# First chunk's global scores by fp32 products of queries that are padded with zeros, without stack transfers

### What is the reference?

```python
# hidden: (2, 1024, 128); H = 16 heads, KVH = 4, HD = 8, LAT = 32, WIN = 32
def global_latent_attn(x, wq, w_kv_down, w_k_up, w_v_up, wo):
    q = split_heads(x @ wq, H)
    latent = x @ w_kv_down
    k, v = split_heads(latent @ w_k_up, KVH), split_heads(latent @ w_v_up, KVH)
    q, k = qk_norm(rope(q, 1e6)), qk_norm(rope(k, 1e6))
    return merge_heads(sdpa(q, repeat_kv(k), repeat_kv(v), causal)) @ wo
# local_gqa_attn: the same with wk, wv of its own, base 1e4, mask 0 <= i - j < 32
y = x + global_latent_attn(rmsnorm(x, norm1_w), ...)
y = y + local_gqa_attn(rmsnorm(y, norm2_w), ...)
x = layernorm(x + y)
# ternary weights: clip(round(W / (mean(abs(W)) + 1e-5)), -1, 1)
x = layernorm(x + relu(x @ Wq1.T + b1) @ Wq2.T + b2)
```

### What does the change do?

The scores of G0 are computed as the local ones are: keys are repeated for the four heads of their group and transposed, queries are evacuated four times with a scale of ones and zeros (`QX.G0` on VectorE, `QY.G0` on ScalarE), and the products are plain fp32. `QD0.G0`, `QD1.G0` and `QA.G0` are gone. The split keys of G0 are still made, later (`N4.G0`, `Q1.G0`, `Q1E.G0`, `KD.G0`), since the queries of G1 need them. The stack numbers shift. The mean and threshold of the ternary weights (`GM`, `T1`, `T2`) and their evacuations stand at other places, the latter on ScalarE; GpSimd's constants for the second batch and for the local part come later; many other tokens change their place by a little. The dummy products at the start change from 4, 23 and 4 to 8, 2 and 21.

```diff
     "pe": """
-        I.4 WD X.G0 WU P0.G0 P1.G0 X.G1 D.23 K.G0 Q0.G0 Q1.G0 P0.G1 P1.G1 D.4 s s a s a s a s K.G1 a s Q0.G1 s a Q1.G1 a s GM
-        a s a s T1 a s T2 a s X.G2 a s a W.L0 s a s P0.G2 a s a s P1.G2 a s a s X.L0 a s a s a s a s P0.L0 a s P1.L0 a s s a a
-        s a K.G2 s a s Q0.G2 a s Q1.G2 a s a s a s a s a s a s X.G3 a s K.L0 s P0.G3 a s P1.G3 a s a Q0.L0 s a a s W.L1 a s
-        X.L1 a s a s K.G3 s a Q0.G3 s Q1.G3 a s P0.L1 a s P1.L1 a s s a s W.L2 a s a W.F0 s a a s a a s a K.L1 s a s Q0.L1 s a
-        a s X.F0 a s X.L2 a s P0.L2 a s H0.F0 s a a s a H1.F0 s a H2.F0 s a H3.F0 s a Y0.F0 s a Y1.F0 s a Y2.F0 s Y3.F0 a s a
...
+        I.8 WD X.G0 WU I.2 P0.G0 P1.G0 X.G1 D.21 K.G0 Q0.G0 P0.G1 P1.G1 s Q1.G0 a s s a s K.G1 a s Q0.G1 a Q1.G1 s X.G2 a s
+        P0.G2 a s a P1.G2 s a s GM a s a s T1 a s a T2 s a K.G2 s a s Q0.G2 a s Q1.G2 a s W.L0 a s a X.L0 s P0.L0 a s P1.L0 a
+        s a s a s a s a s a s a s a s a s a s a s a s a s a s K.L0 s X.G3 s a a s P0.G3 a s P1.G3 a s a Q0.L0 s a a s a s K.G3
+        s a a s W.L1 a s Q0.G3 s Q1.G3 a s X.L1 a s a P0.L1 s a s P1.L1 s a a s a W.F0 s a a s a W.L2 s a K.L1 s a Q0.L1 s s a
+        X.F0 s a a s H0.F0 a s H1.F0 a s H2.F0 a s a H3.F0 s a Y0.F0 s a Y1.F0 s a Y2.F0 s a Y3.F0 s a s X.L2 a s a s P0.L2 a
...
     "act": """
-        XE.G0 M.G0 XE.G1 SQ0.G0 SQ1.G0 GN.G0 KE.G0 Q0E.G0 QA.G0 WS SQ0.G1 e e e e SQ1.G1 e e GN.G1 e e e e e Q0E.G1 e e e e e
-        e e e e e e e e XE.G2 e e e e e e e e e e e e e e e e SQ1.G2 e e e e XE.L0 e e SQ0.G2 e e GN.G2 e e e e SQ1.L0 e e e e
-        e e e e e e e e e e SQ0.L0 e e e e GN.L0 e e XE.G3 e e e e SQ0.G3 e e e e e e SQ1.G3 e e GN.G3 e e e e XE.L1 e e e e e
...
+        XE.G0 M.G0 XE.G1 SQ0.G0 SQ1.G0 GN.G0 KE.G0 QY.G0 e e SQ0.G1 Q1E.G0 WS SQ1.G1 e e GN.G1 e e e e e Q0E.G1 e e e XE.G2 e
+        e SQ0.G2 e e e e SQ1.G2 e e e e GN.G2 e e T1E e e T2E e e e e e e e e e e e e XE.L0 e e e e SQ0.L0 e e e e SQ1.L0 e e
+        e e e e e e e e e e e e e e e e e e GN.L0 e e e e e e e e XE.G3 e e e e SQ0.G3 e SQ1.G3 e e GN.G3 e e e e e e e e e e
...
     "dve": """
-        WDE WQ.0 WUE R0.G0 R1.G0 N1.G0 N2.G0 N3.G0 N4.G0 M.G1 Q1E.G0 R0.G1 R1.G1 WQ.1 HR N1.G1 N2.G1 N3.G1 KE.G1 N4.G1 M.G2 u
-        Q1E.G1 TW T1E T2E u T.L0 WE.L0 M.L0 R0.G2 R1.G2 R0.L0 N1.G2 R1.L0 u N2.G2 N3.G2 N4.G2 KE.G2 M.G3 Q0E.G2 Q1E.G2 N1.L0
-        N2.L0 N3.L0 KE.L0 R0.G3 u R1.G3 T.L1 QX.L0 QY.L0 N1.G3 WE.L1 u N2.G3 M.L1 N3.G3 KE.G3 N4.G3 Q0E.G3 Q1E.G3 R0.L1 u
...
+        WDE HR WQ.0 WUE R0.G0 R1.G0 N1.G0 N2.G0 N3.G0 QX.G0 R0.G1 N4.G0 R1.G1 M.G1 WQ.1 N1.G1 N2.G1 N3.G1 KE.G1 N4.G1 M.G2
+        Q1E.G1 u R0.G2 R1.G2 N1.G2 TW u N2.G2 T.L0 N3.G2 N4.G2 KE.G2 M.G3 Q0E.G2 Q1E.G2 WE.L0 M.L0 R0.L0 R1.L0 N1.L0 u N2.L0
+        N3.L0 KE.L0 R0.G3 u R1.G3 T.L1 N1.G3 QX.L0 N2.G3 QY.L0 u N3.G3 KE.G3 N4.G3 WE.L1 M.L1 Q0E.G3 Q1E.G3 u T.L2 u R0.L1 u
...
     "pool": """
-        LC VS.G0 m m m m m m m m VS.G1 m m m m m m m m m m m m XA.L0 m m m m m m m m m m VS.G2 m m m m m m m m m VS.L0 m m m m
...
+        VS.G0 m m m m m m VS.G1 m m m m m m m m m m m m m m LC VS.G2 XA.L0 m m m m m m m m m m m m m m m VS.L0 m m m m m m m m
...
     "sp": """
-        KD.G0 QD0.G0 QD1.G0 KD.G1 QD0.G1 QD1.G1 MD KD.G2 QD0.G2 QD1.G2 SH.L0 KD.G3 QD0.G3 QD1.G3 SH.L1 ST.F0 SH.L2 SH.L3a
-        SH.L3b ST.F1 ST.F2a ST.F2b ST.F3a ST.F3b
+        KD.G0 KD.G1 QD0.G1 QD1.G1 MD KD.G2 QD0.G2 QD1.G2 SH.L0 KD.G3 QD0.G3 QD1.G3 SH.L1 ST.F0 SH.L2 SH.L3a SH.L3b ST.F1
+        ST.F2b ST.F2a ST.F3a ST.F3b
...
-STACK_SLOT = {"G0": 0, "G1": 1, "L0": 2, "G2": 0, "L1": 3, "G3": 1, "L2": 2, "L3": 3}
+STACK_SLOT = {"G0": 2, "G1": 1, "L0": 3, "G2": 0, "L1": 2, "G3": 1, "L2": 3, "L3": 2}
 
 ORDER = {engine: text.split() for engine, text in ORDER.items()}
 UNITS_BY_FILL = FILL_UNITS.split()
@@ -198,7 +198,7 @@
             bank = banks[i % len(banks)]
             before = taken[bank]
             seen[bank] += 1
-            taken[bank] += 2 if token[:4] == "Q0.L" else 1
+            taken[bank] += 2 if token[:4] == "Q0.L" or token == "Q0.G0" else 1
             steps = STEPS if at > last else LAST_IN_THIRD + 1 if at > third else 0
             table[token] = (bank, seen[bank], before, taken[bank], steps)
         if at < first:
@@ -238,6 +238,8 @@
 CHAINS = [t.split(".")[1] for t in ORDER["pe"] if stage_of(t) == "X"]
 PREP_CHAINS = [c for c in CHAINS if c[0] in "GL"]
 GLOBAL_CHAINS = [c for c in CHAINS if c[0] == "G"]
+
+PLAIN = [c for c in PREP_CHAINS if c[0] == "L" or c == "G0"]
 FFN_CHAINS = [c for c in CHAINS if c[0] == "F"]
 FFN_CHUNKS = list(dict.fromkeys(c[:2] for c in FFN_CHAINS))
 O_CHAINS = [t.split(".")[1] for t in ORDER["dve"] if stage_of(t) == "T"]
@@ -305,12 +307,14 @@
         q_stack = [sb(f"q_stack{i}", [P, GROUP, CHUNK], F32R if i < 2 else F32) for i in range(4)]
         k_stack = {"G": pair("k_stack_g", [P, SEQ], F32R), "L": pair("k_stack_l", [P, WIN + SEQ])}
         head_rows = sb("head_rows", [P, GROUP])
+        h_t = sb("h_t", [P, FF // P, CHUNK])
+
+        k_first = h_t[:, 0, :]
         probs = [sb(f"probs{i}", [P, 2, BANK]) for i in range(RING)]
         acc_t = pair("acc_t", [P, 16, 32])
         sums_inv = sb("sums_inv", [P, 32])
         z, xs = pair("z", [P, CT, D]), pair("xs", [P, CT, D])
         stats, moments = sb("stats", [P, CT, 6]), pair("moments", [P, CT, 2])
-        h_t = sb("h_t", [P, FF // P, CHUNK])
         ident = sb("ident", [P, P])
         ones = sb("ones", [P, P])
         one_hot = sb("one_hot", [P, BANK], BF16)
@@ -434,7 +438,7 @@
                 c = int(chain[1])
                 b, first, tiles = c // 2, first_tile(chain) % KT, n_tiles(chain)
                 if kind == "KD":
-                    bank, _, _, total, _ = SIDE[f"K.{chain}"]
+                    bank, _, _, total, _ = SIDE[f"Q1.{chain}" if chain in PLAIN else f"K.{chain}"]
                     sp.wait_ge(read[bank], total)
                     for r in range(2):
                         at = first * P
@@ -475,14 +479,16 @@
             link(nc.gpsimd.memset(ident[:, :], 0.0))
             nc.gpsimd.affine_select(out=ident[:, :], in_=ident[:, :], compare_op=ALU.not_equal, fill=1.0,
                                     base=0, pattern=[[-1, P]], channel_multiplier=1).then_inc(ident_made, 1)
-            for b in range(BATCH):
+            nc.gpsimd.memset(ones[:, :], 1.0).then_inc(consts, 1)
+
+            def global_values(b):
                 for v in (v_even, v_odd):
                     ins = nc.gpsimd.memset(v[b][:, :, :, :], 0.0)
                 link(ins)
                 for v, col in ((v_even, HD), (v_odd, 2 * HD + HD)):
-                    ins = nc.gpsimd.memset(v[b][:, :, :, col:col + 1], 1.0)
-                if b == 0:
-                    nc.gpsimd.memset(ones[:, :], 1.0).then_inc(consts, 1)
+                    nc.gpsimd.memset(v[b][:, :, :, col:col + 1], 1.0)
+
+            global_values(0)
 
             def local_constants():
                 nc.gpsimd.memset(one_hot[:, :], 0.0)
@@ -520,6 +526,7 @@
                 kind = stage_of(token)
                 chain = token.split(".")[-1]
                 if kind == "LC":
+                    global_values(1)
                     local_constants()
                 elif kind == "m":
                     s = next(step_of_mask)
@@ -590,16 +597,19 @@
                     b_, o_, _, _, _ = SIDE[f"H3.{old}" if old[0] == "F" else last_projection(old)]
                     engine.wait_ge(filled[b_], o_)
                 dst = x_t[i][:, 0:width]
+            elif what == "K" and chain == "G0":
+                dst = k_first[:, 0:width]
             elif what == "K" and chain[0] == "L":
                 at = WIN + (first_tile(chain) % KT) * P
                 dst = k_stack["L"][int(chain[1]) // 2][:, at:at + width]
             elif what[0] in "KQ":
                 n = GLOBAL_CHAINS.index(chain)
-                stacked = k_stacked if what == "K" else q_stacked
-                if n:
-
-                    engine.wait_ge(stacked[GLOBAL_CHAINS[n - 1]][int(what[1:] or 0)], 16 * (2 if what == "K" else 4))
-                dst = (turned_k if what == "K" else turned_q[int(what[1])])[:, 0:width]
+                keys = what == "K" or chain in PLAIN
+                stacked = k_stacked if keys else q_stacked
+                if n and (keys or GLOBAL_CHAINS[n - 1] not in PLAIN):
+
+                    engine.wait_ge(stacked[GLOBAL_CHAINS[n - 1]][int(what[1:] or 0)], 16 * (2 if keys else 4))
+                dst = (turned_k if keys else turned_q[int(what[1])])[:, 0:width]
             elif what[0] == "H":
                 f = int(what[1])
                 for old in ffn_before(chain, 1):
@@ -836,11 +846,11 @@
                 elif kind in ("N2", "N3", "N4"):
 
                     i, n, tiles, part = parity(chain, PREP_CHAINS), PREP_CHAINS.index(chain), n_tiles(chain), int(kind[1]) - 3
-                    what = "K" if part < 0 else f"Q{part}"
-                    turned = [c for c in PREP_CHAINS[:n] if f"{what}.{c}" in SIDE]
```

(85 more changed lines are left out.)

### What does the profiler show before the change?

The page is one execution under the profiler, slowest core; times in us unless marked ns, Lnnn a source line. Parts: engine busy times, 40 slices in busy tenths (PEclk is TensorE's granted clock), DMA queues, the critical chain, the costliest instruction groups (busy, mean ns, idle before and its releaser), DMA issues.

```text
span 260.3 us, 6528 instructions
## 1 busy us (share of the span) xinstructions
PE 216.1 (83%) x2455; PEld 117.8 (45%) x2455; DVE 163.5 (63%) x523; ACT 194.1 (75%) x282; POOL 90.4 (35%) x196
## 2 busy tenths in 40 slices
PE   5965875999877977798897989999987789759890
PEld 3953242443233323344554334324455565647780
DVE  1786397156209813789959882511378989988845
ACT  4226888399999999898879999998787564575441
POOL 8810376302151115865900186100265130701200
PEclk9998599599999999999999999999999999999997
DMA  6507016100000170100161010000001100020011
GB/s 167 155 15 191 0 42 147 37 3 0 0 3 0 35 169 0 29 16 3 42 142 25 0 39 3 1 3 0 3 13 30 43 4 4 25 57 3 0 45 40
DMA packets 12352, 9.95 MB, mean 38 GB/s; under 512 B 3648, under 2 KB 9280, under 8 KB 12320
## 3 DMA queue, kind: packets, MB, share of 16 engines
q1 hardware_dynamic: 11728, 9.18, 14.6%
q10 hardware_dynamic: 592, 0.34, 0.5%
HBM read 2.09 MB, written 1.05 MB: 12 GB/s over the span
## 4 chain that ended last, share of the span: by engine, by line
PE 55%; ACT 15%; DVE 13%; issue 10%; POOL 3%; DMA 2%; SPq 1%; ACTq 1%; DVEq 0%
PE ps L1059 19%; ACT probs L663 13%; PE ps L1027 8%; PE ps L1155 5%; PE ps L1147 5%; PE ps L1066 4%; PE ps L1138 3%; PE ps L1123 3%; PE ps L1019 3%; PE ps L1055 2%; POOL probs L534 2%; DMA q_stack<-turned_q 1%; DMA w_raw_g<-in_L_attn_g_wq 1%; DVE acc_t L751 1%; PE ps L1011 1%
## 5 line engine op out<-in xcount | busy, mean ns | idle before, releaser
L663 ACT ACTIVATE probs<-ps 128x1024 f32<-128x1024 f32 x160 | 153.0, 1030 | 26.1 <-PE ps L1027 16.2
L534 POOL TENSOR_SCALAR_AFFINE_SELECT probs<-probs 128x256 f32<-128x256 f32 (+1 forms) x112 | 50.5, 469 | 81.3 <-ACT probs L663 80.3
L1059 PE MATMUL ps<-probs,v_even 128*32 128x512 f32 (+3 forms) x384 | 41.0, 515 | 9.5 <-POOL probs L534 5.4
L1027 PE MATMUL ps<-q_stack,k_stack_g 32*128 32x512 f32 (+3 forms) x384 | 37.9, 427 | 7.6 <-ACT probs L663 5.6
L1059 PE MATMUL ps<-probs,v_odd 128*32 128x512 f32 (+3 forms) x384 | 40.7, 512 | 2.1 <-POOL probs L534 1.6
L1027 PEld LDWEIGHTS ps<-q_stack,k_stack_g 32*128 32x128 f32 x384 | 17.3, 192 | 48.5 <-ACT probs L663 41.5
L808 DVE COPY v_raw<-ps 128x64 f32<-128x64 f32 x16 | 3.5, 221 | 27.7 <-PE ps L1123 27.7
L1059 PEld LDWEIGHTS ps<-probs,v_even 128*32 128x32 f32 x384 | 9.3, 111 | 21.7 <-ACT probs L663 13.7
L1059 PEld LDWEIGHTS ps<-probs,v_odd 128*32 128x32 f32 x384 | 10.2, 111 | 15.8 <-issue 9.9
L1155 PEld LDWEIGHTS ps<-w2q,h_t 128*128 128x128 f32 x128 | 15.3, 191 | 3.8 <-issue 2.9
L1155 PE MATMUL ps<-w2q,h_t 128*128 128x128 f32 x128 | 16.7, 280 | 0.2 <-ACT h_t L619 0.2
(11 more groups left out here) (129 smaller groups left out, 341.9 us busy)
## 6 DMA issues: line engine op xcount, KB each, us to landing
q_stack<-turned_q SPq DMA_DIRECT2D x30, 128.0 KB, 2.4
x<-in_L_attn_hidden SPq DMA_DIRECT2D x4, 256.0 KB, 4.1
k_stack_g<-turned_k SPq DMA_DIRECT2D x8, 128.0 KB, 2.4
v_shift<-v_turn SPq DMA_DIRECT2D x3, 192.0 KB, 2.4
out<-x SPq DMA_DIRECT2D x2, 256.0 KB, 2.5
out<-x SPq DMA_DIRECT2D x4, 128.0 KB, 1.8
w1n<-in_L_ffn_W SPq DMA_DIRECT2D x1, 256.0 KB, 2.8
w2n<-in_L_ffn_W SPq DMA_DIRECT2D x1, 256.0 KB, 3.0
```

The lines of the kernel that those rows point to most:

```text
L534: ins = nc.gpsimd.affine_select(out=blk, in_=blk, compare_op=ALU.is_ge, fill=0.0, base=0, pattern=[[0, len(run)], [1, P]], channel_multipl ...
L663: nc.scalar.activation(probs[step % RING][:, :, :], ps[:, bank:bank + 2, :], ACT.Exp, scale=SCALE)\
L1027: ins = nc.tensor.matmul(ps[:, banks[g], at:at + width], k[rows[g], kt * P:(kt + 1) * P], q[rows[g], 2 * unit.part + h, q0:q0 + width], st ...
L1059: ins = nc.tensor.matmul(ps[rows, unit.bank, q0:q0 + width], (v_even, v_odd)[h][b][:, kt, g, :], p[:, g % 2, at:at + width], start=first a ...
```

### How fast was the old version?

| what | value |
|---|---|
| time, median of 3 runs | 261.25 us |
| profiled execution, its own time | 262.02 us |
| its span in the profile | 260.3 us |
| granted TensorE clock, mean | 0.967 |
| TensorE busy | 216.1 us (83%) |
| ScalarE busy | 194.1 us (75%) |
| VectorE busy | 163.5 us (63%) |
| GpSimd busy | 90.4 us (35%) |

### What did the forecast say?

The prediction took the waits before the first score, then TensorE, over nine tenths busy from 50 us, as the bound. Saved 4.1 us, added 5.6, about 5 of it absorbed: minus 3.5, so 257.8 us, range 254.5 to 262.0.

### Faster or slower?

New time over old: 1.031, so slower.

The changed kernel takes 270.31 us (median of 4 runs, 268.38 to 271.29), the kernel before 262.03 us (4 runs, 260.65 to 263.0). The ratio is 1.031, with a 95% interval of 1.023 to 1.039: slower by 3%. The profiled execution took 270.38 us, its span is 268.5 us.

A forecast was written before the change was run, and what follows sets the result against it.

The forecast's parts named there:

- The first score comes at 19.2 us, 4.1 us earlier: Start of the kernel: transfers behind the keys' split give way to small operations, transposes and evacuations; first score near 19.2 us.
- The two evacuations: Scaled evacuations on VectorE before the first score, each at about the 0.69 us of the evacuation they resemble.
- the eight small operations: VectorE operations that replace part of the transfers before the first score, estimated at 1.8 us.
- A plain fill costs 1.07 us instead of 0.51, ten of them 5.6 us: First chunk's scores on TensorE: plain fp32 fills priced like value-product fills at full clock, plus 5.6 us.
- The clock stays up in the first chunk: TensorE, 24 to 50 us: with the transfer wait gone, a higher clock, worth up to 2.6 of 6.06 us busy.
- Idle time and clock take about 5 of the 5.6 us: First chunk on TensorE: idle time and the better clock should absorb about 5 us of the added work.
- From 50 us on TensorE is over nine tenths busy: From 50 us to the end: the first chunk's saving is carried through, and nothing there is made cheaper.
- The strongest way to a slower kernel: First chunk: clock falls as before, 7.9 us against 4.1 gained, nothing absorbed, 265 us; slower by over 1% had chance 0.15.

### Why was the prediction wrong?

The forecast was 257.8 us, faster by over 1%; measured were 270.31 us against 262.03. **The main cause is the new order of the work in the second part of the kernel, not the new way of computing the scores.** With the plain scores and the old order the kernel took 263.02 us (ratio to before 1.002, 0.998 to 1.007). With the new order and the old scores, transfers included, it took 274.07 us. With the plain scores, and the new order only up to the 75th of the 160 exponentials, it took 263.15 us, as the kernel before.

- *The first score comes at 19.2 us, 4.1 us earlier, and ahead of the keys' split nothing changes.* The time is right (19.08 instead of 23.29 us), partly by luck, as two misses cancel. The two evacuations took 1.41 us as forecast, but the eight small operations took 2.12 us instead of 1.8. And VectorE began them at 14.53 us, where it began that work at 15.10 before: one small operation ahead of them took 0.17 us instead of 1.06, as GpSimd no longer fills its constants beside it, and that outweighs a start 0.3 us later in this kernel.
- *A plain fill costs 1.07 us instead of 0.51, ten of them 5.6 us.* Nearly right: 1.14 us, so 6.3 us for ten. TensorE's busy time rose by 6.4 us.
- *The clock stays up in the first chunk.* Right in the profiled execution: 1.00 from 24 to 50 us, where it was 0.77 on the mean (0.57 to 32 us, 1.00 to 40, 0.75 to 50). It is not sure for every execution: two variants of the kernel with the same start had it at half for 3.4 us near 23 us.
- *Idle time and clock take about 5 of the 5.6 us.* Mis-sized. From the 1st to the 51st exponential the kernel needed 63.21 us instead of 59.49, so 3.7 us of the added 6.3 were not absorbed, and they ate the 3.6 us by which the exponentials began earlier. At the 51st both kernels stand alike, at 83.46 and 83.31 us. With this term right, the forecast would have been "no difference", which is what the plain scores in the old order measured in the time. (In that kernel's profile 1.8 us were not absorbed by the 51st, and the lead that was left was lost from the 152nd to the 160th.)
- *From 50 us on TensorE is over nine tenths busy, so what the first chunk saves is carried to the end; the ternary weights' work only moves.* This step failed, and it is the one that turned no gain into a loss of 8 us. It put the rewritten lists of all engines at nothing, as if the change touched the first chunk only. The nine tenths were also read from one row, 50 to 80 us; in the kernel before TensorE is busy for 88.18 of the 100 us from 50 to 150 and for 31.61 of the 40 us from 200 to 240. The profile after loses 3.7 us from the 118th to the 126th exponential, 0.9 and 1.2 us in the next two pieces, and 2.2 us behind the last.
- *The strongest way to a slower kernel was a clock that falls in the first chunk.* It did not fall there. It fell later: from 161.4 us for 3.4 us, from 209.2 for 3.4 and from 239.9 for 6.8.

What happens at the first of the late places is shown by taking it out and by putting it in. VectorE squares a tile ahead of the evacuations of the second local chunk's queries, which begin 1.8 us later than before (156.93 and 155.11 us). TensorE has one fill of value products less in its list between the transposes of these queries and those that need the bank of the evacuations. It waits 1.84 us for them with ready products behind it, and then runs at half clock. Putting these few tokens into the old order brought the wait and the half clock back (13.00 us instead of 9.53 for eight exponentials). With them the kernel took 265.36 us, and with the new order of the tail alone 265.38 us; the kernel before took 263.47 us beside these two, and 262.16 beside the 263.02 us of the old order. So the ratios to the kernel before, which rise from 1.002 to 1.009 with either, are the fair measure: some 1.8 us each, of the 7.6 us (1.002 to 1.031) between the old and the new order with plain scores. The intervals (from 1.005 and 1.003 up, against 1.007 at most) just overlap. The middle's share was smaller in the time than in its stretch, as the last pieces, which the clock also moves, gave some back.

Not settled is the rest, some 4 us if the two add up. About 0.9 us of it has a place: from the 126th to the 152nd exponential every one of the five profiled kernels with the new second part needs 32.36 or 32.37 us, and every one of the five others 31.44 or 31.45, those with the middle or the tail alone among them. So this piece comes with the order between those two places, whatever the clock did elsewhere, but no run put that order in alone. What remains was not taken apart; the profiles differ there mainly in where the clock falls.

Nor can one token be blamed for the loss: with the squares moved behind the evacuations in the whole change, the stop went (9.89 instead of 13.21 us), but the kernel still took 270.15 us. Its profiled execution lost the time at 23 and 105 us to a fallen clock. The mean granted clocks of its four executions (0.959 to 0.965) lie inside those of the change (0.953 to 0.972), so they do not tell whether the gain from the stop is always lost elsewhere; that stays open.

Nor was the price of the plain products the lever it looked like. With float32r products at half the cost in the new kernel, the time was 271.5 us: TensorE did less, its clock fell from 22.5 us for 10.2 us, and the first 50 exponentials took 2.1 us longer.

### What carries over to other kernels?

When each engine works through a fixed list, a change of the lists is a change of its own: undo it alone and the new method alone before either is judged. Count instructions with constant work (here the exponentials) through both traces; the piece where the lead changes shows where to look, which here was 100 us behind the new code. A piece that is the same in every trace with one order belongs to the order; one that varies among them is moved by the clock as well, and one profile of each kernel does not part the two. And before a token is moved, look at what frees the buffer that the next engine's next token needs, since an engine that works in order waits there with ready work behind it.

### What did the runs show of the hardware?

**Less work, lower clock.** TensorE's granted clock took two levels in these traces, full and half (2.4 and 1.2 GHz). With float32r products in the first chunk of the changed kernel, TensorE had the smaller busy time from 24 to 50 us (21.36 against 22.83 us) and the lower clock (0.83 against 1.00), with no gain in time; the plain products in the old order had 1.00 and 21.23 us, so busy time alone does not tell the level. Between 12 and 60 us the three profiled kernels with float32r products in the first chunk had the clock at half for 13.6 to 17.1 us, the seven with plain ones for 0 to 3.4 us; two of the three also wait for transfers there, so only the float32r variant of the change shows the products' part. The Trainium skill, "TensorE: Matmul & The Clock Gate", Part 1, section "What's actually happening", says that half rate is the default state and that recent activity of the array releases it. The trace agrees as far as the two levels go, and the falls after 161 us follow waits of 1.14, 0.48 and 1.84 us close together.

**One fall, twice the price.** In the kernel after, the wait at 158 us is 1.84 us, and the stretch around it grew by 3.68 us. The value products behind it took 1.95 us for the 1.07 of full clock.

**GpSimd slows VectorE.** In the kernel before, VectorE's operation on 128x4 elements ahead of the keys' split took as long as GpSimd's fill of a tile with a constant beside it:

```profile
11.42 1.06 DVE L831 TENSOR_SCALAR spread<-sum_sq 128x4 f32<-128x4 f32 x1 [0.54 <-ACT square L674]
```

```profile
11.52 0.94 POOL L507 MEMSET v_own<- 128x1024 f32 x1
```

In the kernel after, where GpSimd fills that tile later, the same operation took 0.17 us:

```profile
11.73 0.17 DVE L841 TENSOR_SCALAR spread<-sum_sq 128x4 f32<-128x4 f32 x1 [0.54 <-ACT square L684]
```

It took 1.06 us too with the plain scores and the old order, and 0.17 us with the old scores and the new order, so the operation is 0.9 us shorter where the constants come later. In the later stretch, one of the four squares of a tile took 1.36 us (its neighbour 0.28) while GpSimd added two tiles, here in the timeline of the kernel after:

```profile
153.06 1.28 POOL L572 TENSOR_TENSOR x<-x 128x512 f32<-128x512 f32 x1
154.76 1.27 POOL L577 TENSOR_TENSOR z<-xs,b2b 128x512 f32<-128x512 f32 x1 [0.42 <-DVE xs L960]
```

The four `xs` operations on VectorE took 2.13 us while the first of these ran, and 1.23 us before, when it did not (a GpSimd TENSOR_SCALAR of 1.18 us ran beside them there). Moving the squares ahead of the evacuations thus cost them 2.3 us, not the four times 0.28 that the operations take undisturbed. The Trainium skill, "GPSIMD Engine Reference", section "1. Specifications", says that GpSimd shares its SBUF interfaces with VectorE and contends with VectorE instructions that run in a 2-port perf mode or have two SBUF inputs. The trace agrees for the squares, which multiply a tile with itself: 1.36 us against 0.28.
